# A routed feed-forward stage on Trainium2: its row blocks taken in pairs, with more buffers

## The chip, the cores and the metric

One core of one Trainium2 chip runs the whole program. The metric is the device time of one execution in microseconds (us); lower is better. The engines named below are PE (TensorE, matmul), PEld (its weight load), ACT (ScalarE), DVE (VectorE), POOL (GpSimd) and SP (SyncE, which here only issues DMAs).

## What is computed

One pre-norm decoder layer on 16 batches of 128 tokens, 256 wide, in fp32: latent attention, a long convolution against a context, and a mixture of experts. The last part matters here:

```python
scores = softmax(x @ gate_w.T);  topk_w, topk_ids = top_k(scores, 6)      # 16 experts
topk_w = topk_w / (topk_w.sum(-1, keepdims=True) + 1e-20)
def _swiglu(x, w13_, w2_):
    g, u = split(x @ w13_.T, 2);  return silu(g) * u @ w2_.T               # 256 -> 2*176 -> 256
for each expert e:  out = out + combine[:, e, None] * _swiglu(x, w13[e], w2[e])
out = out + _swiglu(x, sw13, sw2)                                         # shared expert
```

## The kernel before

The program runs in stages one after the other: attention (a loop over 16 batches), then the convolution with gate and shared expert (16 steps, written out), then the routed experts. In the second stage POOL scatters every token's normalized row, six times, into a DRAM array `routed_rows`, sorted by expert. The routed stage then reads that array in blocks of 128 rows: 96 (`FULL`) blocks whose expert is read from a table at run time and 16 further ones, one per expert, with fixed experts, so `NBLK` is 112.

A block b passes through these operations, each on one engine, tied by semaphores:

1. SP loads 128 rows of 273 floats (256 values, 16 weights, a token number) into a row buffer `x_blk[b % AHEAD]` (L510). `AHEAD` is 8. From the ninth block on it waits until the scatter of block b - AHEAD has landed, since that scatter takes its row numbers from the same buffer.
2. PE turns the rows, two transposes (`turn_block_x`, L1538); ACT rounds the result to `xT_hi` (L814), DVE takes the remainder to `xT_lo` (L1206).
3. PE multiplies up (`up_block`, six matmuls of 352 columns, L1234 to L1236); ACT takes the silu (L805); DVE multiplies by the other half and by the row's weight, in two instructions (`hidden_block`, L1082 and L1084), into a product buffer `hid`.
4. PE turns the product (`turn_block_h`, two transposes, L1453); ACT rounds to `hT_hi` (L810); DVE takes the remainder to `hT_lo` (L1201).
5. PE multiplies down (`down_block`, five matmuls of 256 columns, L1458 to L1462); ACT copies the result to one of four output buffers `y_out` (`take_y`, L822), waiting first until the scatter of four blocks ago has landed.
6. POOL scatters the 128 result rows with an added sum (L662) into one of three arrays in DRAM, in turn; a scatter waits for the landing of the one three blocks earlier.

`all_blocks` writes out the order on every engine: in step s PE does up of block s, turns the product of s - 1, turns the rows of s + 2, and does down of s - 2. ACT and DVE follow in the same order:

```python
for s in range(NBLK + 2):
    step(some(s), some(s - 1), some(s - 2), some(s + 2))   # cur, h, y, x
```

Before every eighth of the first 96 blocks each of PE, DVE and SP reads eight table entries into registers (`eight`). The two arrays beside the output are added to it at the very end by two large DMAs that POOL issues (L667).

Of the kernel before, what the change touches and what calls it, by code (L numbers as in the profile page):

```python
# [52 lines left out]
DUMP = P  # L53
GATE_LINKS = 7
TABLE_LINKS = 12
AHEAD = 8


class Tile:
# [13 lines left out]
def wait(eng, sem, value):  # L73

    if not isinstance(value, int) or value > 0:
        eng.wait_ge(sem, value)
# [21 lines left out]
def build(nc, x, ctx_t, lat_down, lat_gb, lat_up, w_o, toep, gate_w, w_up, w_dn, out):  # L98
# [10 lines left out]
    with ExitStack() as ctx:  # L109
        def sb(name, shape, dt=F32):  # L110
            return ctx.enter_context(nc.sbuf_tensor(name, shape, dt))
# [4 lines left out]
        def sem(name):  # L116
            return ctx.enter_context(nc.semaphore(name))
# [25 lines left out]
        xT_lo = [sb(f"xT_lo{i}", [P, DC, P], F32R) for i in range(2)]  # L143
        hT_hi = sb("hT_hi", [P, 4 * P], F32R)
        hT_lo = sb("hT_lo", [P, 4 * P], F32R)
        lent_rest = sb("lent_rest", [P, 4 * 4 * P - 8 * P])

        st = sb("st", [P, 2, 6])
        mv = sb("mv", [P, 2])
# [39 lines left out]
        def carve(stage, cols):  # L189
            first = at[stage]  # L190
            at[stage] += cols
            assert at[stage] <= SCRATCH, (stage, at[stage])
            return scratch[:, first:first + cols]
# [36 lines left out]
        kv = [carve("b", DC * B * PAIRS), scratch[:, CARVED_A - DC * B * PAIRS:CARVED_A]]  # L230
        x_blk = [carve("c", ROW) for _ in range(AHEAD)]
        y_out = [carve("c", D) for _ in range(Y_BUFS)]

        banks = [bank(f"bank{i}") for i in range(8)]
        score_b = banks[0:4]
# [128 lines left out]
        hb_lo_ready = sem("hb_lo_ready")  # L364
        downb_done = sem("downb_done")
        y_taken = sem("y_taken")
        out_summed = sem("out_summed")
        y_added = [sem(f"y_added{i}") for i in range(ARRAYS)]
        x_blk_loaded = [sem(f"x_blk_loaded{i}") for i in range(AHEAD)]
# [19 lines left out]
            for s in range(HS + 2):  # L389
                step(some(s), some(s - 1), some(s - 2), some(s + 1))  # L390

        def all_blocks(step):

            def some(n):
                return n if 0 <= n < NBLK else None

            for s in range(NBLK + 2):
                step(some(s), some(s - 1), some(s - 2), some(s + 2))

        def eight(eng, row, b, least, most):  # L400

            return nc.values_load_multi_w_load_instructions(
                row[0:1, b:min(b + 8, row.shape[1])], engines=[eng.engine], min_val=least, max_val=most,
                skip_runtime_bounds_check_because="experts and rows are held to their ranges by minima")[1]
# [268 lines left out]
        def _(act):  # L673
# [129 lines left out]
            def silu_block(b):  # L803
                act.wait_ge(upb_done, b + 1)
                a.activation(sil[b % 2], up_b[b % 2][:, 0:I], ACT.Silu).then_inc(silub_done, 1)  # L805

            def round_block_h(b):
                o = b % 2 * 2 * P
                act.wait_ge(hb_turned, b + 1)
                a.copy(hT_hi[:, o:o + 2 * P], hb_b[b % 2][:, 0:2 * P]).then_inc(hb_hi_ready, 1)  # L810

            def round_block_x(b):
                act.wait_ge(xb_turned, b + 1)
                a.copy(xT_hi[b % 2][:, :, :],  # L814
                       xb_b[b % 2][:, 0:D].rearrange("p (c n) -> p c n", c=DC)).then_inc(xb_hi_ready, 1)

            def take_y(b):
                act.wait_ge(downb_done, b + 1)

                if b >= Y_BUFS:  # L820
                    act.wait_ge(y_added[(b - Y_BUFS) % ARRAYS], ((b - Y_BUFS) // ARRAYS + 1) * 16)
                a.copy(y_out[b % Y_BUFS], yb_b[b % 2][:, 0:D]).then_inc(y_taken, 1)  # L822

            def block_step(cur, h, y, x):
                if cur is not None:
                    silu_block(cur)
                if h is not None:
                    round_block_h(h)
                if x is not None:
                    round_block_x(x)  # L830
                if y is not None:
                    take_y(y)

            round_block_x(0)
            round_block_x(1)
            all_blocks(block_step)


        @block.vector
        def _(dve):  # L840
# [237 lines left out]
            def gated(dst, sil_of, up_of, weight):  # L1078
                if weight is None:
                    v.tensor_tensor(dst[:, 0:I], sil_of[:, :], up_of[:, I:2 * I], ALU.mult)  # L1080
                    return v.tensor_tensor(dst[:, P + DUP:P + DUP + IR], sil_of[:, P:I], up_of[:, I + P:2 * I], ALU.mult)  # L1081
                v.scalar_tensor_tensor(out=dst[:, 0:I], in0=sil_of[:, :], scalar=weight, in1=up_of[:, I:2 * I],  # L1082
                                       op0=ALU.mult, op1=ALU.mult)
                return v.scalar_tensor_tensor(out=dst[:, P + DUP:P + DUP + IR], in0=sil_of[:, P:I], scalar=weight,  # L1084
                                              in1=up_of[:, I + P:2 * I], op0=ALU.mult, op1=ALU.mult)
# [107 lines left out]

            def hidden_block(b, e):
                dve.wait_ge(silub_done, b + 1)
                gated(hid[b % 2], sil[b % 2], up_b[b % 2], x_blk[b % AHEAD][:, bass.ds(e + D, 1)]).then_inc(hb_made, 1)

            def rest_block_h(b):
                o = b % 2 * 2 * P
                dve.wait_ge(hb_hi_ready, b + 1)  # L1200
                v.tensor_tensor(hT_lo[:, o:o + 2 * P], hb_b[b % 2][:, 0:2 * P], hT_hi[:, o:o + 2 * P].bitcast(F32),  # L1201
                                ALU.subtract).then_inc(hb_lo_ready, 1)

            def rest_block_x(b):
                dve.wait_ge(xb_hi_ready, b + 1)
                v.tensor_tensor(xT_lo[b % 2][:, :, :], xb_b[b % 2][:, 0:D].rearrange("p (c n) -> p c n", c=DC),  # L1206
                                xT_hi[b % 2][:, :, :].bitcast(F32), ALU.subtract).then_inc(xb_lo_ready, 1)

            expert = []

            def block_step(cur, h, y, x):
                if cur is not None:
                    if cur % 8 == 0:
                        expert.extend(eight(dve, experts, cur, 0, E - 1) if cur < FULL else range(cur - FULL, cur - FULL + 8))
                    hidden_block(cur, expert[cur])
                if h is not None:
                    rest_block_h(h)
                if x is not None:
                    rest_block_x(x)

            dve.wait_ge(table_made, 2)
            rest_block_x(0)
            rest_block_x(1)
            all_blocks(block_step)


        @block.tensor
        def _(pe):
# [222 lines left out]
            def turn_hidden(dst, src):  # L1451
                for j in range(2):
                    ins = nc.tensor.transpose(dst[:, j * P:(j + 1) * P], src[:, j * P:(j + 1) * P], ident[:, :])  # L1453
                return ins

            def contract(dst, o, first, begin, end):
                hi, lo, cols = hT_hi[:, o:o + P], hT_lo[:, o:o + P], bass.ds(first, D)
                mm(dst, hi, wd_hi[:, cols], start=begin, stop=False, skip_group_check=True)  # L1458
                mm(dst, hi, wd_lo[:, cols], start=False, stop=False, skip_group_check=True)
                mm(dst, lo, wd_hi[:, cols], start=False, stop=False, skip_group_check=True)  # L1460
                mm(dst, hT_hi[:, o + P:o + 2 * P], wd_rest[:, cols], start=False, stop=False, skip_group_check=True)
                return mm(dst, hT_lo[:, o + P:o + 2 * P], wd_rest[:, cols], start=False, stop=end,  # L1462
                          skip_group_check=True)

            def up(t, i):
# [12 lines left out]
            def down(t):  # L1478
                pe.wait_ge(hT_lo_ready, t.n + 1)

                wait(pe, out_made, t.n)
                for i in range(NS):
                    ins = contract(down_b[:, 0:D], i * 2 * P, (E + i) * D, i == 0, i == NS - 1)
                ins.then_inc(down_done, 1)

            def count_rows():
# [61 lines left out]
            def turn_block_h(b):  # L1548
                pe.wait_ge(hb_made, b + 1)

                wait(pe, hb_lo_ready, b - 1)
                turn_hidden(hb_b[b % 2][:, 0:2 * P], hid[b % 2]).then_inc(hb_turned, 1)

            def down_block(b, e):
                pe.wait_ge(hb_lo_ready, b + 1)

                wait(pe, y_taken, b - 1)
                contract(yb_b[b % 2][:, 0:D], b % 2 * 2 * P, e * D, True, True).then_inc(downb_done, 1)

            expert = []  # L1560

            def block_step(cur, h, y, x):
                if cur is not None:
                    if cur % 8 == 0:
                        expert.extend(eight(pe, experts, cur, 0, E - 1) if cur < FULL else range(cur - FULL, cur - FULL + 8))
                    up_block(cur, expert[cur])
                if h is not None:
                    turn_block_h(h)
                if x is not None:
                    turn_block_x(x)  # L1570
                if y is not None:
                    down_block(y, expert[y])

            pe.wait_ge(table_made, 2)
            turn_block_x(0)
            turn_block_x(1)
            all_blocks(block_step)

# [56 lines left out]
```

## Time and profile before

| | us |
|---|---|
| median of three runs | 771.55 (770.35 to 773.97) |
| the profiled execution, its own time | 769.23 |
| its span, first to last instruction | 767.5 |
| PE busy | 658.9 (86%) |
| DVE, ACT, POOL busy | 506.0, 378.9, 417.1 |

The profile is of one execution; its span leaves out some 1.7 us at the ends that its own time holds. Matmuls are pipelined, so that the sum of their durations is more than the time they take up: the spacing of their starts is what counts. The routed stage lasts from 476.64 us (first turn of rows) to 733.61 us (start of the last scatter).

### The profile page before, as it was taken

To read this page: it belongs to the slowest core of one execution; us is meant where nothing else is said; L and a number is where in the kernel's file an instruction comes from. 1 tells how busy PE (TensorE), PEld (TensorE's weight loads), DVE (VectorE), ACT (ScalarE), POOL (GpSimd) and SP (SyncE) were. 2 spreads that over 40 slices of the span, in tenths; PEclk is the share of its full clock that TensorE was granted. 3 is DMA by queue.
4 is the path that set the end of the run, shared out by engine and by line. 5 is a ranking of instruction groups with operands and counts; after the bars stand their busy time and mean duration, and the time that the engine had idled before them with its cause. 6 is when DMAs were issued, how large, how long until landed. Compare 5 with 4: busy or idle time off the path is not lost.

```text
span 767.5 us, 16120 instructions
## 1 busy us (share of the span) xinstructions
PE 658.9 (86%) x4614; PEld 594.6 (77%) x4614; DVE 506.0 (66%) x1568; ACT 378.9 (49%) x1056; POOL 417.1 (54%) x464
## 2 busy tenths in 40 slices
PE   3899999999985899999999983999999989999910
PEld 2788888888873788888888882998988988898900
DVE  3789989898865778787887861555555545555500
ACT  2677777777750243333343330555555545555500
POOL 6446454545410265656566562576776757677730
PEclk9999999999985999999999985999999999999965
DMA  3293222222220133333333239477777767777766
GB/s 106 77 308 98 81 80 89 76 90 79 88 60 28 56 106 114 104 116 103 117 107 110 80 109 211 68 126 117 126 123 124 125 102 127 115 121 126 115 112 137
DMA packets 67691, 83.57 MB, mean 109 GB/s; under 512 B 7856, under 2 KB 61744, under 8 KB 67120
## 3 DMA queue, kind: packets, MB, share of 16 engines
q0 software_dynamic: 21280, 32.31, 25.2%
q1 hardware_dynamic: 46352, 50.51, 22.9%
q8 instruction: 32, 0.52, 0.3%
q14 instruction: 27, 0.22, 0.1%
HBM read 43.53 MB, written 43.45 MB: 113 GB/s over the span
## 4 chain that ended last, share of the span: by engine, by line
PE 53%; DMA 17%; issue 9%; DVE 8%; POOL 7%; ACT 3%; SPq 0%; POOLq 0%; DVEq 0%; ACTq 0%
PE bank L1417 8%; PE bank L1408 5%; PE bank L1315 5%; DMA scratch<-routed_rows 5%; DMA out_x<-scratch 4%; DMA routed_sum<-scratch 4%; PE bank L1291 3%; PE bank L1329 2%; PE bank L1453 2%; PE bank L1235 2%; PE bank L1236 2%; PE bank L1234 2%; POOL routed_sum L662 2%; PE bank L1298 2%; PE bank L1261 2%
## 5 line engine op out<-in xcount | busy, mean ns | idle before, releaser
L662 POOL DMA_INDIRECT routed_sum<-scratch x74 | 115.3, 1558 | 50.5 <-ACT scratch L822 45.6
L639 POOL DMA_INDIRECT routed_rows<-scratch,slots x96 | 103.4, 1077 | 26.2 <-issue 26.2
L1082 DVE SCALAR_TENSOR_TENSOR scratch<-scratch,bank 128x176 f32<-128x176 f32 x112 | 44.6, 399 | 104.7 <-ACT scratch L805 104.7
L1234 PE MATMUL bank<-wu_hi,xT_hi 128*128 (+1 forms) x288 | 97.1, 337 | 3.0 <-DVE scratch L1084 1.4
L1235 PE MATMUL bank<-wu_lo,xT_hi 128*128 (+1 forms) x288 | 94.3, 327 | 0.0
L1236 PE MATMUL bank<-wu_hi,xT_lo 128*128 (+1 forms) x288 | 93.8, 326 | 0.0
L662 POOL DMA_INDIRECT out_x<-scratch x38 | 59.3, 1560 | 44.6 <-ACT scratch L822 41.9
L716 ACT ACTIVATE scratch<-bank,nmax 128x128 f32<-128x128 f32 x256 | 72.0, 391 | 18.1 <-DVE nmax L915 17.8
L805 ACT ACTIVATE scratch<-bank 128x176 f32<-128x176 f32 x112 | 35.7, 318 | 73.2 <-PE bank L1236 73.2
L1417 PEld LDWEIGHTS bank<-ident,scratch 128*128 128x128 f32 x576 | 68.1, 192 | 4.4 <-issue 0.3
L1417 PE MATMUL bank<-ident,scratch 128*128 128x128 f32 x576 | 69.5, 275 | 0.0
L1315 PEld LDWEIGHTS bank<-scratch 128*128 128x128 f32 x512 | 64.1, 193 | 2.0 <-issue 1.2
L1538 PE MATMUL bank<-ident,scratch 128*128 128x128 f32 x224 | 46.1, 289 | 21.3 <-DMA scratch<-routed_rows 20.7
L1408 PE MATMUL bank<-scratch 128*128 128x256 f32 (+1 forms) x192 | 62.4, 452 | 0.8 <-ACT lent_rest L768 0.7
L1315 PE MATMUL bank<-scratch 128*128 128x17 f32 x512 | 62.3, 254 | 1.0 <-DVE scratch L908 1.0
L1453 PE MATMUL bank<-ident,scratch 128*128 128x128 f32 x288 | 53.1, 275 | 9.7 <-DVE scratch L1081 9.5
L1234 PEld LDWEIGHTS bank<-wu_hi,xT_hi 128*128 128x128 f32 x288 | 55.3, 192 | 5.3 <-issue 5.3
L1206 DVE TENSOR_TENSOR xT_lo<-bank,xT_hi 128x256 fp32r<-128x256 f32 x112 | 46.4, 415 | 17.0 <-ACT xT_hi L814 16.8
L814 ACT CAST xT_hi<-bank 128x256 fp32r<-128x256 f32 x112 | 42.1, 376 | 27.6 <-PE bank L1538 26.7
L1235 PEld LDWEIGHTS bank<-wu_lo,xT_hi 128*128 128x128 f32 x288 | 55.4, 192 | 0.0
L1236 PEld LDWEIGHTS bank<-wu_hi,xT_lo 128*128 128x128 f32 x288 | 55.3, 192 | 0.0
L1458 PE MATMUL bank<-wd_hi,hT_hi 128*128 (+1 forms) x144 | 52.4, 364 | 2.4 <-DVE hT_lo L1095 2.2
(185 smaller groups left out, 1756.4 us busy)
## 6 DMA issues: line engine op xcount, KB each, us to landing
scratch<-routed_rows SPq DMA_DIRECT2D x112, 136.5 KB, 2.6
scratch<-in_w_up SPq DMA_DIRECT2D x16, 396.0 KB, 3.2
scratch<-in_w_dn SPq DMA_DIRECT2D x16, 288.0 KB, 3.8
routed_sum<-pad_row SPq DMA_DIRECT2D x2, 2176.0 KB, 12.0
scratch<-in_x SPq DMA_DIRECT2D x32, 128.0 KB, 2.1
out_x<-routed_sum POOLq DMA_DIRECT2D x2, 2048.0 KB, 12.6
scratch<-in_ctx_t SPq DMA_DIRECT2D x16, 192.0 KB, 2.5
routed_rows<-pad_row SPq DMA_DIRECT2D x17, 136.5 KB, 6.6
```

The costliest lines, as they stand in the source:

```text
L639: g.indirect_dma_start(xs, bass.IndirectOffsetOnAxis(ap=slots[:, t.p * 8 + k:t.p * 8 + k + 1], axis=0), rows[t.p], None).then_inc(x_scatte ...
L662: g.indirect_dma_start(targets[b % ARRAYS], bass.IndirectOffsetOnAxis(ap=ids, axis=0), y_out[b % Y_BUFS], None, compute_op=ALU.add).then_i ...
L716: ins = a.activation(probs[:, (s % 8) * P:(s % 8 + 1) * P], score_b[r][:, (s % 4) * P:(s % 4 + 1) * P], ACT.Exp, bias=nmax[:, s:s + 1])
L1206: v.tensor_tensor(xT_lo[b % 2][:, :, :], xb_b[b % 2][:, 0:D].rearrange("p (c n) -> p c n", c=DC), xT_hi[b % 2][:, :, :].bitcast(F32), ALU. ...
L1234: mm(out_ap, s_hi, m_hi, start=first, stop=False, skip_group_check=True)
L1235: mm(out_ap, s_hi, m_lo, start=False, stop=False, skip_group_check=True)
L1236: return mm(out_ap, s_lo, m_hi, start=False, stop=last, skip_group_check=True)
L1315: ins = mm(pv_b[:, o:o + DH + 1], probsT[:, q:q + P], vals[:, h, :], start=True, stop=True)
L1408: ins = mm(conv_b[u % 2][:, 0:cols], toep_in[t.p][:, (lc - mc) * P:(lc - mc + 1) * P], kv[t.p][:, o:o + cols], start=(mc == 0), stop=(mc = ...
L1417: ins = mm(sums[:, lc * P:(lc + 1) * P], z[lc][:, s * GP:(s + 1) * GP], ident[:, :], start=(s == 0), stop=(s == SLOTS - 1), skip_group_che ...
L1453: ins = nc.tensor.transpose(dst[:, j * P:(j + 1) * P], src[:, j * P:(j + 1) * P], ident[:, :])
L1458: mm(dst, hi, wd_hi[:, cols], start=begin, stop=False, skip_group_check=True)
```

## The change

The blocks are worked on two at a time. `all_blocks` becomes `all_pairs`, and a step does, on PE: up of both blocks of pair s, turn of the rows of both blocks of pair s + 1, turn of the products of both blocks of pair s - 1, down of both blocks of pair s - 2. ACT and DVE use the same order: first silu (product), then rows, then products, then outputs. There are twelve row buffers instead of eight, four product buffers instead of two, and two sets of `hT_hi` and `hT_lo` instead of one. Two waits guard the new sets: DVE's product of block b waits for the turn of block b - 4, ACT's rounding of the turned product of block b for the down of block b - 4. The new buffers lie where earlier stages have finished; the number of output buffers, of sum arrays and of PSUM banks stays, and so does every arithmetic instruction.

```diff
-AHEAD = 8
+AHEAD = 12
...
-        lent_rest = sb("lent_rest", [P, 4 * 4 * P - 8 * P])
+        with ExitStack() as lent:
+            lent_rest = lent.enter_context(nc.sbuf_tensor("lent_rest", [P, 4 * 4 * P - 8 * P], F32))
+        hT_hi2 = sb("hT_hi2", [P, 4 * P], F32R)
+        hT_lo2 = sb("hT_lo2", [P, 4 * P], F32R)
+        hT_his, hT_los = [hT_hi, hT_hi2], [hT_lo, hT_lo2]
...
+        at["c"] = max(at["c"], CARVED_A - DC * B * PAIRS)
+        hid += [carve("c", 2 * P) for _ in range(2)]
...
-        def all_blocks(step):
+        def all_pairs(step):
             def some(n):
-                return n if 0 <= n < NBLK else None
-            for s in range(NBLK + 2):
-                step(some(s), some(s - 1), some(s - 2), some(s + 2))
+                return (2 * n, 2 * n + 1) if 0 <= n < NBLK // 2 else ()
+            for s in range(NBLK // 2 + 2):
+                step(some(s), some(s - 1), some(s - 2), some(s + 1))
...
                 act.wait_ge(hb_turned, b + 1)
-                a.copy(hT_hi[:, o:o + 2 * P], hb_b[b % 2][:, 0:2 * P]).then_inc(hb_hi_ready, 1)
+                wait(act, downb_done, b - 3)
+                a.copy(hT_his[b // 2 % 2][:, o:o + 2 * P], hb_b[b % 2][:, 0:2 * P]).then_inc(hb_hi_ready, 1)
...
                 dve.wait_ge(silub_done, b + 1)
-                gated(hid[b % 2], ...
+                wait(dve, hb_turned, b - 3)
+                gated(hid[b % 4], ...
...
-            def block_step(cur, h, y, x):            # on PE
-                if cur is not None: ... up_block(cur, expert[cur])
-                if h is not None: turn_block_h(h)
-                if x is not None: turn_block_x(x)
-                if y is not None: down_block(y, expert[y])
+            def pair_step(cur, h, y, x):
+                for b in cur: ... up_block(b, expert[b])
+                for b in x: turn_block_x(b)
+                for b in h: turn_block_h(b)
+                for b in y: down_block(b, expert[b])
```

## Rows read from the trace of the kernel before

**Rows 1.** The page, part 2: the clock granted to PE, 40 slices.

```profile
PEclk9999999999985999999999985999999999999965
```

**Rows 2.** Stretches: length, busy of PE, PEld, DVE, ACT, POOL, clock, DMA share, GB/s.

```profile
486.39:725.19 238.80, 224.20 (x1592) 210.93 (x1591) 132.56 (x427) 135.09 (x425) 165.81 (x107) 0.99 0.75 121
733.61:767.50 33.89, 0.00 (x0) 0.00 (x0) 0.00 (x0) 0.00 (x0) 3.47 (x3) 0.50 0.70 132
```

**Rows 3.** Waits, 480 to 720 us: total us, times, longest.

```profile
PEld bank L1538 <- DMA scratch<-routed_rows: 20.0, 34, 2.8
```

**Rows 4.** Waits of SP's DMA queue, 470 to 768 us.

```profile
SPq L510 <- DMA routed_sum<-scratch: 117.3, 69, 4.2
SPq L510 <- DMA out_x<-scratch: 66.6, 35, 11.3
```

**Rows 5.** The chain that ended last, three windows: start, us, what.

```profile
485.78 3.85 DMA out_x<-scratch
489.78 2.52 DMA scratch<-routed_rows
...
553.89 3.29 DMA scratch<-routed_rows
...
571.48 3.07 DMA scratch<-routed_rows
...
707.25 2.55 DMA scratch<-routed_rows
```

**Rows 6.** Timeline of PE: start us, us, line, operation, tiles.

```profile
479.43 0.49 PE L1234 MATMUL bank<-wu_hi,xT_hi 128*128 x1
479.72 0.49 PE L1235 MATMUL bank<-wu_lo,xT_hi 128*128 x1
...
486.39 0.32 PE L1234 MATMUL bank<-wu_hi,xT_hi 128*128 x1
...
560.35 0.32 PE L1234 MATMUL bank<-wu_hi,xT_hi 128*128 x1
...
561.31 0.38 PE L1453 MATMUL bank<-ident,scratch 128*128 128x128 f32 x2
...
561.87 0.28 PE L1459 MATMUL bank<-wd_lo,hT_hi 128*128 x1
...
562.22 0.28 PE L1462 MATMUL bank<-wd_rest,hT_lo 128*128 x1
562.34 0.32 PE L1234 MATMUL bank<-wu_hi,xT_hi 128*128 x1
...
725.19 0.32 PE L1234 MATMUL bank<-wu_hi,xT_hi 128*128 128x352 f32 x1
```

**Rows 7.** Timelines of ACT and of DVE in the same step.

```profile
561.51 0.32 ACT L805 ACTIVATE scratch<-bank 128x176 f32<-128x176 f32 x1 [0.59 <-PE bank L1236]
...
562.54 0.38 ACT L822 COPY scratch<-bank 128x256 f32<-128x256 f32 x1 [0.16 <-PE bank L1462]
...
561.97 0.40 DVE L1082 SCALAR_TENSOR_TENSOR scratch<-scratch,bank 128x176 f32<-128x176 f32 x1 [0.99 <-ACT scratch L805]
...
562.46 0.42 DVE L1201 TENSOR_TENSOR hT_lo<-bank,hT_hi 128x256 fp32r<-128x256 f32 x1
```

**Rows 8.** Timeline of POOL: a scatter amid the stage, and the last two.

```profile
563.18 1.56 POOL L662 DMA_INDIRECT routed_sum<-scratch  x1 [0.44 <-ACT scratch L822]
...
731.75 1.55 POOL L662 DMA_INDIRECT routed_sum<-scratch  x1 [0.30 <-ACT scratch L822]
733.61 1.56 POOL L662 DMA_INDIRECT out_x<-scratch  x1 [0.30 <-issue]
```

**Rows 9.** The scatters, line L662: issue to landing.

```profile
DMA to landing us min/median/max: 3.6/3.9/5.8
```

**Rows 10.** The loads, line L510: issue to landing.

```profile
DMA to landing us min/median/max: 2.1/2.6/5.2
```

**Rows 11.** Line L1234: PE's idle time before it, us and times.

```profile
issue: 6.3, 14
```

More of the change, by code:

```diff
@@ L366, in build @@
         y_taken = sem("y_taken")
+        hid_cleared = sem("hid_cleared")
         out_summed = sem("out_summed")
@@ L822, in take_y @@
                 a.copy(y_out[b % Y_BUFS], yb_b[b % 2][:, 0:D]).then_inc(y_taken, 1)
-            def block_step(cur, h, y, x):
[L825 to L832, printed above, removed]
+            def pair_step(cur, h, y, x):
+                for b in cur:
+                    silu_block(b)
+                for b in x:
+                    round_block_x(b)
+                for b in h:
+                    round_block_h(b)
+                for b in y:
+                    take_y(b)
             round_block_x(0)
             round_block_x(1)
-            all_blocks(block_step)
+            all_pairs(pair_step)
         @block.vector
@@ L1195, in hidden_block @@
                 dve.wait_ge(silub_done, b + 1)
-                gated(hid[b % 2], sil[b % 2], up_b[b % 2], x_blk[b % AHEAD][:, bass.ds(e + D, 1)]).then_inc(hb_made, 1)
+                wait(dve, hb_turned, b - 3)
+                gated(hid[b % 4], sil[b % 2], up_b[b % 2], x_blk[b % AHEAD][:, bass.ds(e + D, 1)]).then_inc(hb_made, 1)
             def rest_block_h(b):
@@ L1200, in rest_block_h @@
                 dve.wait_ge(hb_hi_ready, b + 1)
-                v.tensor_tensor(hT_lo[:, o:o + 2 * P], hb_b[b % 2][:, 0:2 * P], hT_hi[:, o:o + 2 * P].bitcast(F32),
+                v.tensor_tensor(hT_los[b // 2 % 2][:, o:o + 2 * P], hb_b[b % 2][:, 0:2 * P],
+                                hT_his[b // 2 % 2][:, o:o + 2 * P].bitcast(F32),
                                 ALU.subtract).then_inc(hb_lo_ready, 1)
@@ L1209, in _, with pair_step @@
             expert = []
[L1211 to L1219, printed above, removed]
+            def pair_step(cur, h, y, x):
+                for b in cur:
+                    if b % 8 == 0:
+                        expert.extend(eight(dve, experts, b, 0, E - 1) if b < FULL else range(b - FULL, b - FULL + 8))
+                    hidden_block(b, expert[b])
+                for b in x:
+                    rest_block_x(b)
+                for b in h:
+                    rest_block_h(b)
             dve.wait_ge(table_made, 2)
@@ L1223, in _ @@
             rest_block_x(1)
-            all_blocks(block_step)
+            all_pairs(pair_step)
         @block.tensor
@@ L1454, in turn_hidden, with contract @@
                 return ins
-            def contract(dst, o, first, begin, end):
-                hi, lo, cols = hT_hi[:, o:o + P], hT_lo[:, o:o + P], bass.ds(first, D)
+            def contract(dst, half, o, first, begin, end):
+                hT_h, hT_l = hT_his[half], hT_los[half]
+                hi, lo, cols = hT_h[:, o:o + P], hT_l[:, o:o + P], bass.ds(first, D)
                 mm(dst, hi, wd_hi[:, cols], start=begin, stop=False, skip_group_check=True)
@@ L1460, in contract @@
                 mm(dst, lo, wd_hi[:, cols], start=False, stop=False, skip_group_check=True)
-                mm(dst, hT_hi[:, o + P:o + 2 * P], wd_rest[:, cols], start=False, stop=False, skip_group_check=True)
-                return mm(dst, hT_lo[:, o + P:o + 2 * P], wd_rest[:, cols], start=False, stop=end,
+                mm(dst, hT_h[:, o + P:o + 2 * P], wd_rest[:, cols], start=False, stop=False, skip_group_check=True)
+                return mm(dst, hT_l[:, o + P:o + 2 * P], wd_rest[:, cols], start=False, stop=end,
                           skip_group_check=True)
@@ L1482, in down @@
                 for i in range(NS):
-                    ins = contract(down_b[:, 0:D], i * 2 * P, (E + i) * D, i == 0, i == NS - 1)
+                    ins = contract(down_b[:, 0:D], 0, i * 2 * P, (E + i) * D, i == 0, i == NS - 1)
                 ins.then_inc(down_done, 1)
@@ L1551, in turn_block_h @@
                 wait(pe, hb_lo_ready, b - 1)
-                turn_hidden(hb_b[b % 2][:, 0:2 * P], hid[b % 2]).then_inc(hb_turned, 1)
+                turn_hidden(hb_b[b % 2][:, 0:2 * P], hid[b % 4]).then_inc(hb_turned, 1)
             def down_block(b, e):
@@ L1557, in down_block, with pair_step @@
                 wait(pe, y_taken, b - 1)
-                contract(yb_b[b % 2][:, 0:D], b % 2 * 2 * P, e * D, True, True).then_inc(downb_done, 1)
+                contract(yb_b[b % 2][:, 0:D], b // 2 % 2, b % 2 * 2 * P, e * D, True, True).then_inc(downb_done, 1)
             expert = []
[L1562 to L1572, printed above, removed]
+            def pair_step(cur, h, y, x):
+                for b in cur:
+                    if b % 8 == 0:
+                        expert.extend(eight(pe, experts, b, 0, E - 1) if b < FULL else range(b - FULL, b - FULL + 8))
+                    up_block(b, expert[b])
+                for b in x:
+                    turn_block_x(b)
+                for b in h:
+                    turn_block_h(b)
+                for b in y:
+                    down_block(b, expert[b])
             pe.wait_ge(table_made, 2)
@@ L1576, in _ @@
             turn_block_x(1)
-            all_blocks(block_step)
+            all_pairs(pair_step)
 def kernel(x, ctx_2048, L0_attn_W_dq, L0_attn_W_uq, L0_attn_q_ln_g, L0_attn_q_ln_b, L0_attn_W_dkv, L0_attn_W_ukv,
```

## The prediction

> **What bounds the kernel now.** I read the page first, then the stage's stretches, its waits, the chain that ended last, and last the timelines of one step. Only the routed stage is touched; what follows it (two large DMAs at a standing PE) stays as it is [rows 2]. In the stage I take the 53 pairs between the up of block 4 and that of block 110: 486.39 to 725.19 us [rows 6], 238.80 us, 2.25 us a block, at nearly full clock and with the DMA engines 75% busy [rows 2].
>
> What would a block cost on PE if nothing were late? The timeline shows such a step from 560.35 to 562.34 [rows 6], 1.99 us: six ups at 0.16 us from start to start (0.96), four transposes and the first down 0.56, the other four downs 0.47. A down is thus 0.1175 us, a transpose 0.11. The stage pays 0.26 us a block more than that.
>
> Where it goes is seen in the waits: PE's transposes of rows wait for their load (20.0 us on the weight side alone) [rows 3], and SP, which issues the loads, stands for 183.9 us waiting for scatters to land, to get a row buffer free [rows 4]. The chain that ended last runs in a circle: load, transposes, up, down, copy, scatter, landing, load. The load at 553.89 comes back as the load of eight blocks later at 571.48, and from the load of block 8 (489.78) to that of block 104 (707.25) there are 217.47 us for 96 blocks, 2.27 each [rows 5]. So eight row buffers set the pace, not PE.
>
> That circle can be added up from rows. In a step that starts at 0, the row transposes begin at 0.96 + 0.22 = 1.18. The down's last matmul begins at 1.87, its copy at 2.19 (562.54 after 560.35) [rows 6, 7], the scatter at 2.83 (563.18) [rows 8]; it lands 3.9 later [rows 9], SP issues the load 0.15 later (485.78 + 3.85 against 489.78) [rows 5], and the load lands 2.6 later [rows 10]: 9.48. It is wanted by the transposes of the block eight further on, four steps later: 4 x 1.99 + 1.18 = 9.14. Even at medians it is 0.34 late, and every late DMA comes on top.
>
> **The change part by part.** *Arithmetic.* None is added or taken away. A pair step on PE is 12 x 0.16 + 8 x 0.11 + 10 x 0.1175 = 3.98 us, twice the old one: longer runs of one kind save nothing, as the unhindered step shows no loss where the kind changes.
>
> *The circle with twelve buffers.* In a pair step from 0 the ups end at 1.92, both row turns at 2.36, both product turns at 2.80. The first down's last matmul begins at 3.27 and the second's at 3.86; copies 0.32 later at 3.59 and 4.18; scatters 0.64 later at 4.23 and, since POOL starts two scatters no closer than 1.86 us (731.75, 733.61) [rows 8], at 6.09 instead of 4.82. Plus 3.9, 0.15 and 2.6, the loads land at 10.88 and 12.74. They are wanted three steps on: 3 x 3.98 + 1.92 = 13.86, the second 14.08. The slack is 2.98 us for the first of a pair and 1.34 for the second, where before 0.34 was lacking. The pairs' longer way thus eats most of the four new buffers, but not all.
>
> *What of the stall stays.* Of the 238.80 us, 106 x 1.99 = 210.9 are PE's own steps. Reading eight table entries into registers stops PE 6.3 us in 14 stops [rows 11], 0.45 each; 11 such reads fall here, 4.95 us, and stay. The remaining 22.9 us are 13.25 rounds of eight blocks at 1.73, of which 0.34 is the lack at medians and 1.39 late DMAs: scatters take up to 5.8 us instead of 3.9, loads up to 5.2 instead of 2.6 [rows 9, 10]. After the change there are 8.8 rounds of twelve blocks. If the slack of 1.34 covers all of it, 0 stays; if denser traffic takes the slack away, 8.8 x 1.39 = 12.3. I take 3, a third of a microsecond a round, nearer to nothing, because only one block in two has the small slack and only the latest DMAs pass it. These 53 pairs then take 210.9 + 4.95 + 3 = 218.9 us: 19.9 saved.
>
> *The start.* No down lies in the first two steps to cover the way from the second up to the next pair's first: silu 0.36 after the last matmul begins (at 1.76), product 0.46 later, remainder of the rows 0.49 after that [rows 7], 0.42 long, 0.06 to PE: 3.55 us from the step's start. The clock is low there [rows 1], a matmul 0.29 instead of 0.16 [rows 6]: block 0's ups end at 479.43 + 3 x 0.29 = 480.3, block 1's last begins near 481.55, the up of block 2 follows at 481.55 + 1.79 = 483.3, that of block 4 at 486.9 to 487.1 against 486.39: 0.6 lost. In a full step the same 3.55 lies under 3.98.
>
> *The end.* Before, the last scatter starts 8.42 us after the up of block 110 (725.19 to 733.61) [rows 6, 8]. Now that up opens the last full step; the scatter of block 105 starts at 6.09 - 3.98 = 2.11 after it, and six more at 1.86 each bring the last to 13.27. 4.85 lost, POOL setting the end.
>
> *The two new waits, the second set, the product buffers.* Products four blocks back were turned, and downs four blocks back done, a whole step before; behind the waits stand the next row remainder on DVE and the output copies and next silu on ACT, and neither is held. Cost 0; ACT and DVE have 104 and 106 us idle in the stretch [rows 2]. SP's order of loads and POOL's of scatters are the old ones.
>
> *Sum.* 19.9 - 0.6 - 4.85 = 14.4. From the profiled execution's own 769.23 us this gives 754.8. The median of the runs is 2.3 above it, so the forecast is 757.1.
>
> **The rivals.** *Late DMAs take the slack.* The same bytes in less time raise the DMA share from 0.75 to about 0.82 (0.75 x 238.8 / 218.9). If that makes scatter and load together 1.3 us slower, the second block of each pair stands as before, 12.3 stay instead of 3, and the time is 766.4. For it: the slack is small beside maxima of 5.8 and 5.2. Against: at 75% the medians lie close above the minima of 3.6 and 2.1 [rows 9, 10]. The Trainium skill (DMA: Bandwidth & Descriptors, section Latency and other measured facts) says that access to HBM takes 0.2 us on average and 2 at high load. By that, an estimate, each of the two landings could grow by 1.8 us, 3.6 together against 1.34 of slack, which is 2.3 a round of six pairs, 0.38 a pair, and the 19.9 would be gone; no row here shows such a shift at the present load.
>
> *The output buffers hold ACT, and it gets slower.* Four output buffers are now two pairs. ACT's copy of a pair's second block, at 4.18 of its step, needs the scatter of four blocks ago, which started at 6.09 of the step before the last and lands at 9.99, when 4.18 + 7.96 = 12.14 is due: 2.1 us of slack. Behind that copy stands the next silu. From a landing of 6.05 on, steps grow by half the excess; the change loses from a step of 4.31 (53 x 4.31 + 4.95 + 5.45 = 238.8), a landing of 6.7. At 7.0 the step is 4.45 and the time 779. Against it: the longest of 112 landings is 5.8 [rows 9].
>
> *The way from up to next up sets the step.* It has 0.43 us of cover. Were it 0.9 longer than its rows, again a step of 4.45 and 779. Against: each link is read from a step that had them all.
>
> *The change doesn't do what it says*, because the loads are late for themselves and not for a buffer: steps stay at 4.51 a pair, start and end are lost, 777. Against: SP's 183.9 us [rows 4], and a load landing in 2.6.
>
> **How the numbers follow.** The forecast 0.72, alone from 750 (the table reads hidden too, nothing late: 749) to 762; late DMAs 0.14, spread from 762 to 769; output buffers 0.05; the way to the next up 0.05; no effect 0.04. 750 to 767 leaves out some 0.18, nearly all above. No measurement of this kernel tells less than 0.5%, 3.9 us: faster is the forecast and most of the late-DMA case, 0.81; the same 0.05; slower 0.14.
>
> **What would show it.** Right: starts of a pair's first ups 3.98 us apart in most steps; PE's wait for loads under 5 us; SP still waiting for scatters, DMA share near 0.82; up of block 4 near 487, last scatter some 13 us after the up of block 110, the tail behind it unchanged. Wrong: waits before the second row turn of each pair (late DMAs), silu waiting late with copies before it (output buffers), ups waiting for DVE's row remainder in each step (the way to the next up), landings well over 3.9 and 2.6.

## The result, and the profile after

The changed kernel takes 754.25 us (median of 4 runs, 748.44 to 755.15) against 772.76 us for the kernel before (770.35 to 774.56). The two medians alone give a ratio of 0.976; the ratio estimated from the runs, as it is given with the experiments below too, is 0.9726, 95% interval 0.9685 to 0.9766. Faster by 18.5 us by the medians; the forecast was 14.4 faster, to 757.1. The profiled execution took 754.04 us, its span is 752.3.

The stretches, with the columns of [rows 2]. The first is again the 53 pairs from the up of block 4 to that of block 110, the second what follows the start of the last scatter:

```profile
489.94:704.86 214.92, 212.56 (x1590) 209.61 (x1591) 132.05 (x427) 132.04 (x423) 162.09 (x104) 1.00 0.81 130
718.15:752.30 34.15, 0.00 (x0) 0.00 (x0) 0.00 (x0) 0.00 (x0) 3.47 (x3) 0.50 0.68 131
```

The pairs take 214.92 us instead of 238.80; 218.9 was forecast. The DMA engines are busy 81% instead of 75%, the tail has not changed beyond 0.3 us. A step on PE, the timeline as in [rows 6] (L1244 is the first up, L1549 the row turns, L1463 the product turns, L1469 the first matmul of a down):

```profile
591.58 0.32 PE L1244 MATMUL bank<-wu_hi,xT_hi 128*128 x1
...
593.50 0.60 PE L1549 MATMUL bank<-ident,scratch 128*128 128x128 f32 x4
593.94 0.60 PE L1463 MATMUL bank<-ident,scratch 128*128 128x128 f32 x4
594.29 0.36 PE L1469 MATMUL bank<-wd_hi,hT_hi 128*128 x1
...
595.51 0.32 PE L1244 MATMUL bank<-wu_hi,xT_hi 128*128 x1
```

Twelve ups in 1.92 us, the two groups of four turns 0.44 apart, the next pair after 3.93; the median of the steps is 3.97 where 3.98 was summed. PE's waits behind the up of block 4, from 490.5 to 704.86 us, against [rows 3]. They are counted on the side of the weight load (PEld), and "issue" stands for time in which the engine waited for nothing that the profile shows; here it is the stop behind a read of table entries:

```profile
PEld bank L1549 <- DMA scratch<-routed_rows: 3.7, 6, 0.7
...
PEld bank L1244 <- issue: 0.3, 1, 0.3
```

PE still waits for a load six times, at most 0.7 us. SP's waits, against [rows 4], stay long, 158.9 us instead of 183.9, as twelve buffers are soon in use; they hold PE up in those six waits at most.

From issue to landing, first the scatters (L669) and then the loads (L517), against [rows 9, 10]:

```profile
DMA to landing us min/median/max: 3.7/4.0/5.2
```

```profile
DMA to landing us min/median/max: 2.1/2.7/4.0
```

The end, on POOL, against [rows 8]. Six scatters follow that of block 105 (706.98) with 1.86 us between starts:

```profile
706.98 1.56 POOL L669 DMA_INDIRECT out_x<-scratch  x1 [0.30 <-DMA routed_sum<-scratch]
...
716.30 1.55 POOL L669 DMA_INDIRECT routed_sum<-scratch  x1 [0.30 <-issue]
718.15 1.56 POOL L669 DMA_INDIRECT out_x<-scratch  x1 [0.30 <-issue]
```

So where did the time come from? From its first load to its last scatter the stage took 259.84 us before (473.78 to 733.61) and takes 241.88 (476.27 to 718.15): 18.0 saved, made of 23.9 in the 53 pairs, 1.0 lost ahead of them (13.66 instead of 12.62 us from the first load to the up of block 4) and 4.87 lost behind them (13.29 instead of 8.42). That the two profiled executions differ by 15.2 us alone is due to what lies ahead of the stage: the first load is issued 2.5 us later, most of it because the last scatter of rows before it took 9.96 us to land instead of 8.28. In the profiles of the kernels below this first load is issued anywhere from 471.3 to 478.9 us, though their edits touch only the routed stage. So the stage's own length tells more than one total.

### The profile page after: what moved, and what is told of

Read it like the earlier page. It is cut to its first block, busy times and chain, and to the rows that moved or that the text cites. A ratio compares the mean times of both kernels' runs of the same rounds, so it can differ in the third digit from the quotient of the medians.

```text
span 752.3 us, 16336 instructions
## 1 busy us (share of the span) xinstructions
PE 649.4 (86%) x4614; PEld 594.5 (79%) x4614; DVE 505.7 (67%) x1568; ACT 376.1 (50%) x1056; POOL 417.5 (55%) x464
## 4 chain that ended last, share of the span: by engine, by line
PE 55%; DMA 19%; DVE 8%; issue 8%; POOL 6%; ACT 3%; SPq 0%; POOLq 0%; DVEq 0%; ACTq 0%
PE bank L1427 7%; DMA routed_sum<-scratch 7%; PE bank L1325 5%; PE bank L1418 5%; PE bank L1301 4%; DMA scratch<-routed_rows 3%; DMA routed_rows<-scratch,slots 3%; DMA out_x<-scratch 3%; PE bank L1463 3%; PE bank L1246 3%; PE bank L1245 3%; PE bank L1244 3%; PE bank L1339 3%; POOL routed_rows L646 2%; PE bank L1308 2%
## 5 line engine op out<-in xcount | busy, mean ns | idle before, releaser
L669 POOL DMA_INDIRECT routed_sum<-scratch x74 | 115.3, 1558 | 33.2 <-ACT scratch L830 14.1
L1244 PE MATMUL bank<-wu_hi,xT_hi 128*128 (+1 forms) x288 | 96.1, 334 | 2.4 <-DVE xT_lo L1216 2.3
L669 POOL DMA_INDIRECT out_x<-scratch x38 | 59.3, 1560 | 45.7 <-ACT scratch L830 36.8
L1427 PE MATMUL bank<-ident,scratch 128*128 128x128 f32 x576 | 69.5, 275 | 0.0
L1244 PEld LDWEIGHTS bank<-wu_hi,xT_hi 128*128 128x128 f32 x288 | 55.2, 192 | 3.6 <-issue 3.4
L1463 PE MATMUL bank<-ident,scratch 128*128 128x128 f32 x288 | 44.7, 278 | 9.6 <-DVE scratch L1089 9.6
L830 ACT COPY scratch<-bank 128x256 f32<-128x256 f32 x112 | 42.0, 375 | 18.3 <-PE bank L1473 11.8
L1216 DVE TENSOR_TENSOR xT_lo<-bank,xT_hi 128x256 fp32r<-128x256 f32 x112 | 42.5, 418 | 10.7 <-ACT xT_hi L822 10.5
L1469 PE MATMUL bank<-wd_hi,hT_hi 128*128 (+1 forms) x144 | 47.0, 327 | 2.6 <-DVE hT_lo L1103 2.2
L896 DVE TENSOR_TENSOR keys_split<-bank,keys_split 32x512 fp32r<-32x512 f32 x64 | 43.9, 687 | 6.0 <-ACT keys_split L710 4.5
```

The source lines that it names most:

```text
L669: g.indirect_dma_start(targets[b % ARRAYS], bass.IndirectOffsetOnAxis(ap=ids, axis=0), y_out[b % Y_BUFS], None, compute_op=ALU.add).then_i ...
L1244: mm(out_ap, s_hi, m_hi, start=first, stop=False, skip_group_check=True)
L1427: ins = mm(sums[:, lc * P:(lc + 1) * P], z[lc][:, s * GP:(s + 1) * GP], ident[:, :], start=(s == 0), stop=(s == SLOTS - 1), skip_group_che ...
```

## Experiments

The first four kernels below ran beside the kernel before on one chip, where its median was 771.03 us (11 runs); the last four ran on another, where it was 768.07 (17 runs). The ratios are to these.

**Twelve buffers without the pairs.** One line changed in the kernel before.

```diff
-AHEAD = 8
+AHEAD = 12
```

> The order of the kernel before, one block at a time, with twelve row buffers instead of eight and nothing else changed. Theory (the row buffers set the pace): the circle of a block still takes 9.48 us from the step in which its down is done, but the load is wanted eight steps on, at 17.1 us, so 7.6 us of slack; steps fall from 2.25 to about 2.0 us, PE waits for loads under 2 us in all, and neither the slower start nor the longer end of the pairs is paid: 22.9 us or more saved, 745 to 750 us, so faster than the pairs by 4 to 9 us. Rival (the pairs do it: long runs of one kind of work hide the waits, and the buffers only feed them): little is gained, 765 to 773 us.

Measured: 745.73 us (743.43 to 748.68), ratio 0.968 (0.9636 to 0.9723). The 106 blocks take 212.37 us:

```profile
490.70:703.07 212.37, 212.33 (x1592) 209.19 (x1591) 131.34 (x426) 131.40 (x425) 165.69 (x107) 1.00 0.82 133
```

PE's wait for loads from 480 to 720 us, on the weight side, is down to

```profile
PEld bank L1538 <- DMA scratch<-routed_rows: 0.2, 1, 0.2
```

and the last scatter starts 8.42 us after the up of block 110, exactly as before the change. The buffers alone give all of the gain and more; the pairs cost.

**The changed kernel itself, on the same chip.**

> The changed kernel itself, for comparison beside the others: 754 us, 18 us under the kernel before. Both theories.

Measured: 751.93 us (749.96 to 753.88), ratio 0.9762 (0.9723 to 0.9801), so 6.2 us above single blocks with the same buffers. The profiles agree: 239.67 us from first load to last scatter against 233.46. In this execution the 53 pairs took 212.62 us, a little less than in the first.

**Pairs with sixteen buffers.** The further four buffers lie behind the product buffers.

```diff
-AHEAD = 12
+AHEAD = 16
...
-        x_blk = [carve("c", ROW) for _ in range(AHEAD)]
+        x_blk = [carve("c", ROW) for _ in range(12)]
...
         hid += [carve("c", 2 * P) for _ in range(2)]
+        x_blk += [carve("c", ROW) for _ in range(AHEAD - 12)]
```

> The pairs with sixteen row buffers. Theory: with twelve, the 53 pair steps from the up of block 4 to that of block 110 cost 214.9 us against 210.9 of PE's own, and what is left is the latest loads; with 5.3 us of slack for a pair's second block and 6.9 for its first those go too: 2 to 4 us saved, 750 to 752 us, PE's wait for loads under 0.5 us. Rival (what is left is PE's reading of the table and the clock): no difference, 754 us.

Measured: 749.67 us (746.33 to 752.17), ratio 0.9723 (0.9679 to 0.9766). The interval overlaps that of twelve buffers, so the times alone don't part them; the profile does. The 53 pairs take 210.58 us with PE busy in all of it, and no wait for a load is left:

```profile
491.78:702.36 210.58, 210.58 (x1590) 209.47 (x1591) 131.55 (x427) 131.44 (x423) 162.09 (x104) 1.00 0.81 130
```

That is PE's own time, 106 x 1.987, with eleven table reads inside it. The stretch is 4.3 us shorter than with twelve buffers in the first profile, 2.0 shorter than in the second. So what twelve buffers left over were late loads in the main; the stops of table reads shown there are 0.3 us in the first profile and, two of 0.24 and 0.23, 0.5 in the second.

**Pairs with eight buffers.**

```diff
-AHEAD = 12
+AHEAD = 8
```

> The pairs with eight row buffers, all else as changed. Theory: the loads of a pair's second block land at 12.74 us of the step that did its down, and are then wanted one step on, at 6.1: each four pairs 6.6 us late, and late transfers on top, so a step of 5.6 to 6.0 us instead of 4.06: 835 to 860 us, far slower than the kernel before. Rival (the pairs do it): 754 to 765 us.

Measured: 1130.1 us (1126.58 to 1133.62), ratio 1.4672 (1.4574 to 1.4771). Far slower than before, as the theory had it, but by four to six times what it gave (359 us, not 64 to 89): a step of 11.19 us on average (592.86 / 53; the median is 11.30), not 5.6 to 6.0.

```profile
484.80:1077.66 592.86, 347.96 (x1591) 315.46 (x1591) 151.14 (x427) 151.57 (x423) 162.27 (x105) 0.73 0.30 48
```

What failed is the account: it paid the lateness once in four pairs. But the four steps of a circle of four pairs are three steps from the rows' turn to the down, which are as long as any other, and one more. If s is the step and L the time outside PE's steps (copy, scatter, landing, load), the circle is 4s = 3s + L, so s = L. From the prediction's own numbers L is 12.74 - 2.14 = 10.6 us. One round of it, from PE's and POOL's timelines: the two row turns of a step, which wait for their loads; the second scatter of that step; and the second row turn of the next step, which waits for the load that this scatter let go:

```profile
710.90 0.69 PE L1549 MATMUL bank<-ident,scratch 128*128 128x128 f32 x2 [3.64 <-DMA scratch<-routed_rows]
712.56 0.69 PE L1549 MATMUL bank<-ident,scratch 128*128 128x128 f32 x2 [0.96 <-DMA scratch<-routed_rows]
...
717.71 1.56 POOL L669 DMA_INDIRECT routed_sum<-scratch  x1 [0.30 <-issue]
...
723.84 0.69 PE L1549 MATMUL bank<-ident,scratch 128*128 128x128 f32 x2 [0.99 <-DMA scratch<-routed_rows]
```

From turn to scatter it is 5.15 us where the prediction's numbers give 6.09 - 2.14 = 3.95 (the granted clock was 0.73 in these steps), from scatter to turn 6.13 where they give 6.65: 11.28 together.

In general the shortest step is L over the number of steps that the buffers leave beside the block's own way, or PE's own time where that is longer: 8.30 / 4 = 2.075 for single blocks with eight buffers, 10.6 / 3 = 3.53 for pairs with twelve. The next two kernels were built on this.

**Pairs with ten buffers.** `AHEAD = 10`, else as changed.

> The pairs with ten row buffers. Outside PE's steps lie 12.74 - 2.14 = 10.6 us, up to 11.3 as with eight buffers, where one step was left for them and the step took 11.29 us. Ten buffers leave two steps. Theory (a stop lengthens every step that lies in the circle, so the step is that latency over the steps left for it): 5.3 to 5.65 us a pair, 281 to 299 us for 53 pairs, 818 to 840 us. Rival (the account of the prediction and of the run with eight buffers: lateness is paid once in each round of all buffers): 2.6 us late in five pairs, 4.5 a pair, 238 us, 776 to 785 us.

Measured: 832.84 us (831.35 to 834.34), ratio 1.0837 (1.0752 to 1.0922), in the range of the new account and 48 us above that of the old one.

```profile
492.47:785.11 292.64, 237.98 (x1591) 221.80 (x1591) 136.65 (x427) 137.16 (x423) 162.09 (x104) 0.95 0.61 96
```

292.64 us for 53 pairs is 5.52 a step on average, so L = 2 x 5.52 = 11.0 us, between the 10.6 summed and the 11.19 of eight buffers. The steps are not even: their median is 5.01 and the longest took 10.45.

**Single blocks with nine buffers.** `AHEAD = 9` in the kernel before.

> The order of the kernel before with nine row buffers, one more than before. What lies outside PE's own steps in the circle of a block is 9.48 - 1.18 = 8.30 us; it has to fit into the steps that the buffers leave, here five instead of four, 9.95 us at 1.99. Theory (only this sum matters): 1.65 us of slack, so only the latest transfers still stop PE: 106 blocks in 212 to 217 us, 746 to 751 us, nearly all of the gain of twelve buffers. Rival (each further buffer brings its share, since transfers are late at random): a quarter of the 25 us that twelve buffers saved, 765 us.

Measured: 746.57 us (744.63 to 748.82), ratio 0.971 (0.9663 to 0.9756), not to be told from twelve buffers. One buffer more than before, and the 106 blocks take 213.66 us; their stretch and its waits:

```profile
490.85:704.51 213.66, 213.52 (x1593) 209.22 (x1591) 131.41 (x426) 131.76 (x425) 165.65 (x107) 1.00 0.83 134
```

```profile
PEld bank L1538 <- DMA scratch<-routed_rows: 1.2, 5, 0.3
```

Five waits of 1.2 us in all are left. The rival, that each buffer brings a share, falls.

**The table reads moved.** In the kernel before, PE now reads its eight table entries behind the up that comes before, instead of directly ahead of the up that needs them.

```diff
-                    if cur % 8 == 0:
-                        expert.extend(eight(pe, experts, cur, ...) ...)
+                    if cur == 0:
+                        expert.extend(eight(pe, experts, 0, 0, E - 1))
                     up_block(cur, expert[cur])
+                    nxt = cur + 1
+                    if nxt % 8 == 0 and nxt < NBLK:
+                        expert.extend(eight(pe, experts, nxt, 0, E - 1) if nxt < FULL else ...)
```

> The kernel before, with PE's readings of eight table entries moved from ahead of an up to behind the up before it, so ahead of the turns' waits. Theory (a reading stops PE only because its sequencer was held at the wait for a load just before and has no matmuls queued ahead): the readings run while six ups are under way, the 11 stops of 0.45 us go, and as they lay in the circle the time falls by 2 to 5 us, 766 to 769 us. Rival (the loads set the pace and PE stands for them instead): 771 us.

Measured: 767.31 us (762.07 to 769.04, 12 runs) against 768.07 (17 runs), ratio 0.9978 (0.9948 to 1.0008). The stops ahead of the ups are gone, as the idle time before L1234 shows against [rows 11] (the one that is left lies ahead of block 0). But five other stops now stand where the read went, behind the up and before the product turn (the second fence, 486 to 718 us):

```profile
issue: 1.0, 1
```

```profile
PEld bank L1453 <- issue: 1.5, 5, 0.5
```

The time does not follow clearly: the interval allows from 4.0 us saved to 0.6 lost, and leaves both theories standing. The stage of this one profile is shorter (231.77 us for the 106 blocks, 7.0 less), more than all stops of the reads before the change explain (4.3 us, see below), so it carries other chance as well.

**Both: single blocks, twelve buffers, reads moved.**

> One block at a time, twelve row buffers, the readings moved as well. Theory: nothing holds the sequencer any more, a reading costs 0.1 us in the run with twelve buffers (steps of 4.08 for two blocks with a reading, 3.98 without), so 1 us is saved at most, not to be told from 745.7 us; 106 blocks in 211 us. Rival (the readings cost 0.45 wherever they stand): the same 745.7 us too, but with 212.4 us for the 106 blocks.

Measured: 743.41 us (741.74 to 746.05), ratio 0.9674 (0.9627 to 0.9721). The fastest of all, though its interval overlaps that of twelve buffers alone. PE is busy in every microsecond of the 106 blocks, and they take what they took in pairs with sixteen buffers:

```profile
488.34:698.99 210.65, 210.65 (x1593) 208.49 (x1592) 131.43 (x426) 131.61 (x425) 165.67 (x107) 1.00 0.83 134
```

So with a read moved out of the way, single blocks reach PE's own time, with less to start and to end than pairs. Against twelve buffers alone (212.37 us), moving the eleven reads saves 1.7 us here, 0.16 each.

## Why the prediction held, and where a step of it failed

*The row buffers set the pace.* Right, and shown: more of them without any pair (twelve, or nine) gives the whole gain, fewer of them with the pairs takes it away and 60 to 360 us more.

*Pairs save nothing in PE's arithmetic.* Right: 3.97 us a step against 3.98 summed, and 210.58 us in pairs against 210.65 in single blocks at their best.

*The circle with twelve buffers has 1.34 us of slack, and 3 us of late loads stay.* Right in size: the 53 pairs take 4.3 us more than with sixteen buffers, of which 0.3 is a stop of a table read, so some 4 are late loads (3.7 by PE's waits); in the second profile of the same kernel the whole excess was 2.0, 0.5 of it stops of reads. The 3 us lie between the two, but they were a choice between 0 and 12.3 and no sum, so that there is luck in how near they came. Scatters and loads became slower by 0.1 us each at a DMA share of 0.81 [rows 9, 10], not by the 1.3 together that the rival of late DMAs needed. The Trainium skill (DMA: Bandwidth & Descriptors, section Latency and other measured facts) puts the access to HBM at 0.2 us on average and 2 us at high load. The direction is seen here, from issue to landing: medians of 3.8 and 2.3 us with eight buffers in pairs at a DMA share of 0.30 against 4.0 and 2.7 at 0.81; but the whole of it is 0.6 us for both.

*What of the stall is what.* The prediction paid lateness once in a round of all buffers. That account was wrong, as the pairs with eight buffers showed: a stop also lengthens the steps between. It made the lack of single blocks with eight buffers too small, 0.34 us in eight blocks where 8 x (2.075 - 1.99) = 0.68 is due, and the share of late transfers too large; the 12.3 us of the late-DMA rival rest on the same account. The forecast did not suffer, since where slack is left over the two accounts say the same. What the mended one gives as the shortest step, beside the mean step measured (us a block for single blocks, us a pair for pairs):

| order, buffers | L over steps left | PE's own | measured |
|---|---|---|---|
| single, 8 | 8.30 / 4 = 2.075 | 1.99 | 2.25 |
| single, 9 | 8.30 / 5 = 1.66 | 1.99 | 2.02 |
| pairs, 8 | 10.6 / 1 = 10.6 | 3.98 | 11.19 |
| pairs, 10 | 10.6 / 2 = 5.3 | 3.98 | 5.52 |
| pairs, 12 | 10.6 / 3 = 3.53 | 3.98 | 4.06 |

It holds as a lower bound: what is measured lies 1 to 9% above the larger of the two. Of the 0.26 us a block that the kernel before lost it explains 0.085; how the rest divides into late transfers and table reads is not shown.

*The table reads stop PE for 4.95 us, and stay.* This step failed, and it is the term that made the forecast too small. It was already too large for the kernel before: of the 14 stops in [rows 11], one of 1.05 us lies ahead of block 0 and three are PE's side of stops that the weight side counts as well. Among the 106 blocks there are ten, 4.3 us in all (waits from 486 to 726 us):

```profile
PEld bank L1234 <- issue: 4.3, 10, 0.6
```

In the changed kernel one of 0.3 us is left, behind a late load, and the median step with a read is as long as one without, 3.97. The read itself is not shorter; these are its durations on PE's sequencer (min/median/max in ns), 668 at the median where it was 592 before:

```profile
L409 PEldq TENSOR_LOAD <-experts x12: 590/668/911, 479.3 to 658.7; - x12
```

What changed is what PE has to do meanwhile. Before, the read at 566.29 us begins with the last three matmuls of a down to run, and 0.52 us of it shows. In the pairs, ten down matmuls stand at the end of a step, 1.18 us of work: the read at 594.39 begins behind the first of them and is covered. It is not always so: in the second profile of the same kernel a read at 529.62 began with five to run, and 0.24 showed. Single blocks with twelve buffers, where the stop for the load is gone too, pay the 0.16 us a read named above, and none when the read is moved. That the reads are covered is shown; how much of the time before the change was theirs is not, as the kernel with eight buffers and moved reads was not clearly faster.

*The start loses 0.6.* It lost 1.0 in this pair of profiles; too small. The up of block 2 comes 5.44 us after that of block 0 where 4.9 was summed, and the up of block 4, which waits 0.68 us for DVE's row remainder, 3.73 after that of block 2 where 3.55 was summed. Over the five profiles of each order, though, the way from the first load to the up of block 4 is 12.6 to 13.5 us in single blocks and 13.5 to 13.8 in pairs, 13.0 and 13.7 on average, so that 0.6 may be as near as 1.0.

*The end loses 4.85.* 4.87, and 13.2 to 13.3 us from the up of block 110 to the last scatter in all five profiles with pairs, whatever the buffers, against 8.42 to 8.64 in those with single blocks.

*The sum.* In the stage, 14.4 forecast and 18.0 measured: 4.7 for the reads (4.95 counted as staying, 0.3 measured), less 0.7 because PE's own steps and the late loads took 214.6 us and not 213.9, less 0.4 for the start. The other rivals did not appear: ACT's copies waited for scatters only at the very end, and ups did not wait for row remainders in full steps.

## What to carry to other kernels

Where a buffer's way out leads through DMAs, sum what lies outside the bounding engine's steps and divide it by the steps that the buffers leave beside the work's own way through the pipeline; that is the shortest step, and the first buffer that brings it under the engine's own time can bring nearly all, as the ninth did here. Working on items in pairs lengthens the way itself, so it takes buffers before it gives any, and it pays a longer start and end: try the buffers alone first. A stop that stands behind another stop may go with it, so look at whether a small cost is still uncovered once the large one is gone.

## What the runs showed of the hardware

A read of table entries into PE's registers took 0.59 to 0.91 us on its sequencer in the changed kernel, and stopped PE's weight loads for anything from 0.59 us (single blocks, eight buffers) to nothing (pairs, sixteen); in the three reads followed above, the less matmul work was still to run as they began, the longer the stop. In pairs with eight buffers, PE's granted clock averaged 0.73 in the 53 steps, that is, in part of them at 1.2 GHz instead of 2.4, with waits of 3.6 and 1.0 us in the step shown; with ten buffers it was 0.95, and 1.00 in the kernels that kept PE busy in nearly all of the same stretch. POOL started two of these scatters no closer than 1.85 us in any of the ten profiles.
